# Decoder layer on one core: squares on ScalarE for a layer norm, transposes moved into the mix, the last two tiles summed apart

## The chip, the cores and the metric

One Trainium2 chip; the program runs on one of its cores. The time is the device time of one execution in microseconds (us). Five engines work side by side, each through its own list of instructions in order: TensorE (PE: matmuls and transposes), VectorE (DVE), ScalarE (ACT), GpSimd (POOL) and SyncE (SP), which issues the DMAs here. They wait for one another on semaphores: an instruction that finishes raises one, and a waiting instruction holds up all that stands behind it on its engine.

## What is computed

1024 tokens in 8 tiles of 128, width 256, in fp32. Three blocks, each behind a layer norm without weights, each added to the residual `x`:

```python
x = x + attn(layernorm(x))    # 16 heads, decayed linear attention, gated, times Wo
x = x + xattn(layernorm(x))   # softmax(q k^T) of the context, times layernorm(x)
x = x + ffn(layernorm(x))     # 2 shared + 4 of 16 routed experts
# layernorm: (x - mean) / sqrt(var + 1e-5), over the 256 columns of a token
# xattn: energy = q k^T; attention = softmax(energy); x_m = einsum('bln,bmn->blm', normed, attention)
# ffn: route by sigmoid(h @ gate.T), then silu(h gw^T) * (h uw^T), weighted, @ dw^T
```

## The kernel before

Most matmuls of fp32 numbers are done as three passes over numbers split into a high and a low part (`mm3`, L1354 to L1356). ScalarE makes the high parts, VectorE or GpSimd the low ones. The order on each engine is written out by hand; there is no scheduler.

The run has three stretches. The 16 heads of attention take the first 390 us. Then comes the transition: the rest of the attention's projection, the context attention, the norms ahead of it and behind it. The 18 experts fill the rest, and the sums are stored at the end.

The change touches the transition and the end. The names there:

- `project_last(h, u)` (L1568 for `h` = 1, L1354 to L1356 for `h` = 0) is the last projection. Unit `u` is two tiles, in its own PSUM bank `p_acc[u]` (banks 2 to 5). A finished unit raises `p_full`. Units 0 and 1 are half 0 of the tokens, units 2 and 3 half 1.
- `add_stats` on VectorE adds a unit to `x` (L1195, 512 columns) and takes the statistics of each tile (L979). `norm_factors` makes `rstd` and `nmr` out of these, in 14 small dependent steps (L934 to L974). `half_norm` writes the normed half (VectorE L985, ScalarE L588, two tiles each).
- `half_transpose(i, c)` on TensorE (L1365) turns half `c` of norm `i` round, and `half_out` on ScalarE (L596) copies it out of banks `2c` and `2c + 1`. Before the experts VectorE also makes the low part (`half_low`, L994). Norm 1 stands before the context attention, norm 2 before the experts.
- `energies(b)` on TensorE fills the bank `energy[b]`, which is bank 0, 1, 4 or 7; `context_max` on VectorE (L1023) and `context_exp` on ScalarE (L740, tiles 2b and 2b + 1, raising `x_exp`) read it. `context_soft` (L748) divides, `context_weights` (PE, L1416) turns round, `context_att` (ACT, L754) copies out.
- Bank 4 is both `energy[2]` and `p_acc[2]`. So `project_last(0, 2)` waits until the exponentials of tiles 4 and 5 have been read out of it: `pe.wait_ge(x_exp, 6)`.
- `mix(c, us)` (PE, L1350) multiplies the attention with the normed half `c`, into the units `us`. The router's logits and the experts' first matmuls (L1354 to L1356) need `half_low(2, 0)`.
- `rw_lo` (DVE, L1216) is the low part of the router's weights.
- At the end, `y_acc[u]` holds the experts' sums of two tiles; VectorE adds each to `x` (L1344), and SP stores it (L433).

Of the kernel before, what the change touches and what calls it, by code (L numbers as in the profile page):

```python
# [28 lines left out]
TT = T // P  # L29
# [98 lines left out]
def decoder_layer(nc, x_in, ctx_in, xw_in, xb_in, wb_in, bb_in, w_in, prm_in, wv_in, wo_in,  # L128
# [5 lines left out]
    with ctx:  # L134
# [3 lines left out]
        def sem(name):  # L138
            return ctx.enter_context(nc.semaphore(name))
# [103 lines left out]
        p_acc = bank[2:6]  # L243
        mix_acc = bank[4:8]
        energy = (bank[0], bank[1], bank[4], bank[7])

# [37 lines left out]
        obet_ready, dmask_ready = sem("obet_ready"), sem("dmask_ready")  # L284
        zeros_ready = sem("zeros_ready")
        r_full, r_score = sem("r_full"), sem("r_score")
        r_tok_full, r_tok_ready = sem("r_tok_full"), sem("r_tok_ready")
# [10 lines left out]
        def _(sp):  # L298
# [131 lines left out]
            load_route(E_ROUTED - 1, 1)  # L430
            for u in range(TT // 2):
                sp.wait_ge(y_added, u + 1)
                sp.dma_start(out[:, u * N:(u + 1) * N], x[:, u * N:(u + 1) * N]).then_inc(ld["out"], 16)  # L433
            sp.wait_ge(ld["out"], 16 * (TT // 2))

# [147 lines left out]
        def _(act):  # L583
# [276 lines left out]
            nc.scalar.activation(rw_hi, rw, ACT.Copy).then_inc(small_split, 1)  # L860
            context_soft(0)
            context_exp((4, 5))
            context_att(0)
            half_norm(1, 0)
            half_out(1, 0, xT)
            context_exp((6, 7))
            context_soft(1)
# [57 lines left out]
        def _(dve):  # L925
            steps = Steps(dve, dve_step, body=G * 15)

            def norm_factors(tiles, width, first=0):


                st = stats[:, 6 * first:6 * (first + tiles)].rearrange("p (t s) -> p s t", s=6)
                me, m2e, mo, m2o = st[:, 1, :], st[:, 2, :], st[:, 4, :], st[:, 5, :]
                c = slice(first, first + tiles)
                dif = steps.did(nc.vector.tensor_tensor(s_dif[:, c], me, mo, ALU.subtract))  # L934
                nc.vector.tensor_tensor(s_var[:, c], m2e, m2o, ALU.add)
                steps.after(dif)
                a = steps.did(nc.vector.scalar_tensor_tensor(
                    out=s_t[:, c], in0=s_dif[:, c], scalar=width / 4.0, in1=s_dif[:, c],
                    op0=ALU.mult, op1=ALU.mult))
                nc.vector.tensor_tensor(s_sum[:, c], me, mo, ALU.add)  # L940
                steps.after(a)
                a = steps.did(nc.vector.scalar_tensor_tensor(
                    out=s_var[:, c], in0=s_var[:, c], scalar=width * EPS, in1=s_t[:, c],
                    op0=ALU.add, op1=ALU.add))
                steps.after(a)
# [5 lines left out]
                def square_times(factor):  # L951
# [22 lines left out]
                return nc.vector.scalar_tensor_tensor(  # L974
                    out=nmr[:, c], in0=s_sum[:, c], scalar=-0.5, in1=rstd[:, c],
                    op0=ALU.mult, op1=ALU.mult)
# [223 lines left out]

            def norm_half(i, c):
                norm_factors(G, D, G * c).then_inc(ln_rstd, 1)
                half_norm(i, c)
# [3 lines left out]
            context_max(2)  # L1207
            add_stats((0, 1), p_full, p_acc, p_added)
            gated_out(g, k, 1)
            norm_half(1, 0)  # L1210
            context_max(3)
            add_stats((2, 3), p_full, p_acc, p_added)
            context_recip(1)
            norm_half(1, 1)
            dve.wait_ge(small_split, 2)
            nc.vector.tensor_tensor(rw_lo, rw, rw_hi.bitcast(F32), ALU.subtract).then_inc(r_lo_ready, 1)  # L1216
            add_stats((0, 1), x_mix_full, mix_acc, x_mixed)
            norm_half(2, 0)
            add_stats((2,), x_mix_full, mix_acc, x_mixed)
# [121 lines left out]
            for u in range(TT // 2):  # L1341
                dve.wait_ge(y_full, u + 1)
                xs = x[:, u * N:(u + 1) * N]
                nc.vector.tensor_tensor(xs, y_acc[u][:, :], xs, ALU.add).then_inc(y_added, 1)  # L1344


        @block.tensor
        def _(pe):
# [367 lines left out]
            def down(n, m, s, chunks=range(NCH)):  # L1716
# [8 lines left out]
                for c in chunks:  # L1725
                    if m == 1 and c == 1:

                        pe.wait_ge(u_prod, e_count(2, 0))
                    pe.wait_ge(e_lo, n * NCH + (c + 1 - NCH))
                    for t in range(G * c, G * (c + 1)):  # L1730
                        tt = slice(m % 2 * T + t * P, m % 2 * T + (t + 1) * P)
                        ins = mm3(y_acc[t // 2][:, (t % 2) * D:(t % 2 + 1) * D], act_hi[:, tt], act_lo[:, tt],
                                  hi[:, o:o + D], lo[:, o:o + D], m == 1 and t % 2 == 0, m == E_ALL, loose=True)
                        if m == E_ALL and t % 2:
# [110 lines left out]
```

## Time and profile before

| | |
|---|---|
| three runs | 575.11, 576.59, 576.62 us; median 576.59 |
| profiled execution | 574.93 us, span 573.1 us (first to last instruction) |
| busy shares of the span | PE 97%, DVE 75%, ACT 69%, POOL 51% |
| the transition | about 390 to 413.5 us of the span |
| the experts | 413.5 to 569.6 us |
| the end (last sums and stores) | 567.5 to 573.1 us |

All moments below are microseconds from the start of the span. A TensorE row's length overlaps the next row's start, since matmuls are pipelined: the step from start to start is what one costs. A plain fp32 matmul shows as two records, so a mix of 8 matmuls is x16.

### The profile page before, as it was taken

To read this page: it belongs to the slowest core of one execution; us is meant where nothing else is said; L and a number is where in the kernel's file an instruction comes from. 1 tells how busy PE (TensorE), PEld (TensorE's weight loads), DVE (VectorE), ACT (ScalarE), POOL (GpSimd) and SP (SyncE) were. 2 spreads that over 40 slices of the span, in tenths; PEclk is the share of its full clock that TensorE was granted. 3 is DMA by queue.
4 is the path that set the end of the run, shared out by engine and by line. 5 is a ranking of instruction groups with operands and counts; after the bars stand their busy time and mean duration, and the time that the engine had idled before them with its cause. 6 is when DMAs were issued, how large, how long until landed. Compare 5 with 4: busy or idle time off the path is not lost.

```text
span 573.1 us, 9971 instructions
## 1 busy us (share of the span) xinstructions
PE 554.8 (97%) x3406; PEld 487.2 (85%) x3406; DVE 428.9 (75%) x1046; ACT 396.9 (69%) x782; POOL 292.9 (51%) x194
## 2 busy tenths in 40 slices
PE   7889999999999999999999999989899999999997
PEld 4588899989989999899899898878678888888887
DVE  7679989988998999899989998988966633323333
ACT  3889988879879788788797887776654434333431
POOL 0445746736656567366565673420021665556552
PEclk9999999999999999999999999999999999999999
DMA  6312032032031130230212202210010433333321
GB/s 199 89 68 84 0 121 85 1 121 83 2 121 47 38 121 2 84 114 8 85 51 71 83 1 102 84 29 2 1 56 6 165 130 93 102 129 129 99 76 73
DMA packets 18002, 42.31 MB, mean 74 GB/s; under 512 B 4737, under 2 KB 6529, under 8 KB 17953
## 3 DMA queue, kind: packets, MB, share of 16 engines
q1 hardware_dynamic: 17952, 41.69, 21.8%
q8 instruction: 27, 0.44, 0.3%
q14 instruction: 23, 0.18, 0.1%
HBM read 40.47 MB, written 1.21 MB: 73 GB/s over the span
## 4 chain that ended last, share of the span: by engine, by line
PE 85%; DVE 8%; ACT 4%; issue 1%; DMA 1%; POOL 0%; SPq 0%; DVEq 0%; ACTq 0%; POOLq 0%
PE bank L1354 21%; PE bank L1356 20%; PE bank L1355 20%; PE bank L1350 14%; PE bank L1498 5%; PE bank L1486 4%; ACT tok L678 2%; DMA x<-in_x 1%; DVE stats L979 1%; DVE stats L1059 1%; ACT values L588 1%; DVE x L1195 1%; DVE x L1344 0%; DVE raw L1078 0%; DVE xT_lo L994 0%
## 5 line engine op out<-in xcount | busy, mean ns | idle before, releaser
L1354 PE MATMUL bank<-xT_lo,w_hi 128*128 128x512 f32 x320 | 133.2, 416 | 3.0 <-POOL w_lo L446 1.5
L1356 PE MATMUL bank<-xT_hi,w_hi 128*128 128x512 f32 x320 | 125.7, 393 | 0.0
L1355 PE MATMUL bank<-xT_hi,w_lo 128*128 128x512 f32 x320 | 125.1, 391 | 0.0
L466 POOL TENSOR_TENSOR gated_lo<-gated,gated_hi 128x512 fp32r<-128x512 f32 x30 | 38.7, 1290 | 116.3 <-ACT gated_hi L698 112.6
L678 ACT ACTIVATE tok<-bank,nmr,rstd 128x128 f32<-128x128 f32 x256 | 91.2, 504 | 2.0 <-DVE nmr L974 2.0
L1354 PEld LDWEIGHTS bank<-xT_lo,w_hi 128*128 128x128 f32 x320 | 60.2, 188 | 16.6 <-DVE conv L1078 3.2
L1356 PEld LDWEIGHTS bank<-xT_hi,w_hi 128*128 128x128 f32 x320 | 60.0, 188 | 13.5
L461 POOL TENSOR_TENSOR raw<-tap,raw 128x506 f32<-128x506 f32 x32 | 62.0, 1937 | 17.9 <-DVE raw L1078 13.9
L461 POOL TENSOR_TENSOR conv<-tap,conv 128x506 f32<-128x506 f32 x32 | 61.9, 1936 | 15.6 <-DVE conv L1078 15.6
L1355 PEld LDWEIGHTS bank<-xT_hi,w_lo 128*128 128x128 f32 x320 | 60.4, 189 | 9.0
L1059 DVE BATCH_NORM_STATS2 stats<-bank 128x6 f32<-128x128 f32 x256 | 56.3, 283 | 14.7 <-PE bank L1486 14.7
L1050 DVE TENSOR_TENSOR_SCAN decay<-obet,dmask 128x1536 f32<-128x1536 f32 x16 | 62.0, 3874 | 0.0
L1234 DVE TENSOR_TENSOR conv<-bank,tok 128x512 f32<-128x512 f32 x36 | 24.9, 690 | 43.8 <-PE bank L1356 43.6
L549 POOL TENSOR_TENSOR gate<-conv,tap 128x512 f32<-128x512 f32 x32 | 42.8, 1343 | 20.4 <-DVE conv L1234 13.2
L1242 DVE TENSOR_TENSOR gated_lo<-gate,gated_hi 128x512 fp32r<-128x512 f32 x32 | 23.6, 775 | 38.9 <-ACT gated_hi L857 38.6
L690 ACT ACTIVATE qk<-bank,prm 128x512 f32<-128x512 f32 x64 | 51.6, 846 | 0.0
L857 ACT ACTIVATE gated_hi<-gate 128x512 fp32r<-128x512 f32 x32 | 18.8, 626 | 46.7 <-PE bank L1356 43.0
L1078 DVE SCALAR_TENSOR_TENSOR raw<-bank,prm,raw 128x510 f32<-128x510 f32 x64 | 46.7, 742 | 5.6 <-ACT tap L646 4.4
L1350 PE MATMUL bank<-qk 128*128 128x256 f32 (+1 forms) x256 | 50.2, 329 | 0.5 <-DVE x L1111 0.3
L1078 DVE SCALAR_TENSOR_TENSOR conv<-bank,prm,conv 128x510 f32<-128x510 f32 x64 | 46.7, 742 | 4.5 <-ACT tap L646 3.4
L1350 PEld LDWEIGHTS bank<-qk 128*128 128x128 f32 x256 | 43.3, 190 | 5.6 <-issue 0.7
L1350 PE MATMUL bank<-probs,values 128*128 128x256 f32 (+1 forms) x256 | 47.0, 327 | 0.0
(186 smaller groups left out, 1398.1 us busy)
## 6 DMA issues: line engine op xcount, KB each, us to landing
obet<-obet_rows SPq DMA_DIRECT2D x16, 768.0 KB, 4.4
w_raw<-in_w SPq DMA_DIRECT2D x22, 384.0 KB, 5.0
tap<-route_rows SPq DMA_DIRECT2D x16, 512.0 KB, 4.2
w_raw<-in_w SPq DMA_DIRECT2D x12, 256.0 KB, 2.9
wv_raw<-in_wv SPq DMA_DIRECT2D x8, 256.0 KB, 4.7
wo_raw<-in_wo SPq DMA_DIRECT2D x8, 256.0 KB, 4.9
w_raw<-in_w SPq DMA_DIRECT2D x12, 128.0 KB, 2.1
x<-in_x SPq DMA_DIRECT2D x2, 512.0 KB, 4.7
```

The lines of the kernel that those rows point to most:

```text
L461: nc.gpsimd.tensor_tensor(y, r, y, ALU.add).then_inc(conv_done, 1)
L466: nc.gpsimd.tensor_tensor(gated_lo[:, cc], gated[:, c * N:(c + 1) * N], gated_hi[:, cc].bitcast(F32), ALU.subtract).then_inc(gated_lo_read ...
L549: nc.gpsimd.tensor_tensor(weighted(m, c), prod[:, two(m, c)], wbc[:, s * T + c * N:s * T + (c + 1) * N], ALU.mult).then_inc(e_weighted, 1)
L678: ins = nc.scalar.activation(tok[:, t * P:(t + 1) * P], t_ring[u][:, i * P:(i + 1) * P], ACT.Identity, scale=rstd[:, t:t + 1], bias=nmr[:, ...
L690: nc.scalar.activation(qk[:, u * N:(u + 1) * N], t_ring[u][:, :], ACT.Identity, scale=prm[:, o:o + 1], bias=prm[:, o + 1:o + 2]).then_inc( ...
L1050: nc.vector.tensor_tensor_scan(decay[:, :], obet[:, :], dmask[:, :], 0.0, ALU.mult, ALU.add).then_inc(decay_ready, 1)
L1059: ins = nc.vector.bn_stats(stats[:, 6 * t:6 * t + 6], t_ring[u][:, i * P:(i + 1) * P])
L1078: ins = nc.vector.scalar_tensor_tensor(out=y, in0=r, scalar=prm[:, o + 3 - back:o + 4 - back], in1=y, op0=ALU.mult, op1=ALU.add)
L1350: return nc.tensor.matmul(o, l, r, start=start, stop=stop)
L1354: nc.tensor.matmul(o, l_hi, r_lo, start=start, stop=False, skip_group_check=loose)
L1355: nc.tensor.matmul(o, l_lo, r_hi, start=False, stop=False, skip_group_check=loose)
L1356: return nc.tensor.matmul(o, l_hi, r_hi, start=False, stop=stop, skip_group_check=loose)
```

## The change

In four parts.

1. The first half of norm 1 takes its sums another way. VectorE adds tile by tile (256 columns) and lets the same instruction give the sum of the row. ScalarE then squares the deviations of each tile and sums those (`accum_out`), into the spent buffer `decay`. `norm_factors` needs 10 steps instead of 14 for that half. The four squares stand on ScalarE in front of `context_exp((4, 5))`. `context_exp((6, 7))` moves to the other side of `half_norm(1, 0)`, before `half_out(1, 0)`.
2. TensorE does `half_transpose(2, 0)` between the two units of `mix(1, ...)`, where it stood behind both.
3. `rw_lo` moves on VectorE from behind `half_norm(1, 1)` to behind `half_norm(2, 0)`.
4. The last expert writes tiles 6 and 7 to two banks of their own (0 and 1). VectorE adds the other experts' sums of these tiles to `x` beforehand, then sums and stores three pairs and two single tiles in place of four pairs.

```diff
+        LAST_SUMS = ((0, 2, y_acc[0]), (2, 2, y_acc[1]), (4, 2, y_acc[2]), (6, 1, bank[0]), (7, 1, bank[1]))
@@ SP
-            for u in range(TT // 2):
-                sp.wait_ge(y_added, u + 1)
-                sp.dma_start(out[:, u * N:(u + 1) * N], x[:, u * N:(u + 1) * N]).then_inc(ld["out"], 16)
+            for n, (t, w, _) in enumerate(LAST_SUMS):
+                sp.wait_ge(y_added, n + 1)
+                sp.dma_start(out[:, t * D:(t + w) * D], x[:, t * D:(t + w) * D]).then_inc(ld["out"], 16)
@@ ScalarE
             context_soft(0)
+            for t in range(G):
+                act.wait_ge(p_added, t // 2 + 1)
+                nc.scalar.activation(decay[:, t * D:(t + 1) * D], x[:, t * D:(t + 1) * D], ACT.Square, scale=-float(D),
+                                     bias=s_sum[:, t:t + 1], accum_out=s_var[:, t:t + 1]).then_inc(x_squared, 1)
             context_exp((4, 5))
             context_att(0)
             half_norm(1, 0)
+            context_exp((6, 7))
             half_out(1, 0, xT)
-            context_exp((6, 7))
@@ VectorE
+            def add_sums(us, full, banks, drained):
+                for u in us:
+                    dve.wait_ge(full, u + 1)
+                    for j in range(2):
+                        t = 2 * u + j
+                        xs = x[:, t * D:(t + 1) * D]
+                        ins = nc.vector.scalar_tensor_tensor(out=xs, in0=banks[u][:, j * D:(j + 1) * D], scalar=1.0,
+                                                             in1=xs, op0=ALU.mult, op1=ALU.add,
+                                                             accum_out=s_sum[:, t:t + 1])
+                    ins.then_inc(drained, 1)
...
-            add_stats((0, 1), p_full, p_acc, p_added)
+            add_sums((0, 1), p_full, p_acc, p_added)
             gated_out(g, k, 1)
-            norm_half(1, 0)
+            norm_half(1, 0, True)
...
             norm_half(1, 1)
+            add_stats((0, 1), x_mix_full, mix_acc, x_mixed)
+            norm_half(2, 0)
             dve.wait_ge(small_split, 2)
             nc.vector.tensor_tensor(rw_lo, rw, rw_hi.bitcast(F32), ALU.subtract).then_inc(r_lo_ready, 1)
-            add_stats((0, 1), x_mix_full, mix_acc, x_mixed)
-            norm_half(2, 0)
...
+            dve.wait_ge(e_down, E_ALL - 1)
+            xs = x[:, (TT - 2) * D:TT * D]
+            steps.after(steps.did(nc.vector.tensor_tensor(xs, y_acc[3][:, :], xs, ALU.add)))
+            for n, (t, w, y) in enumerate(LAST_SUMS):
+                dve.wait_ge(y_full, n + 1)
+                xs = x[:, t * D:(t + w) * D]
+                nc.vector.tensor_tensor(xs, y[:, 0:w * D], xs, ALU.add).then_inc(y_added, 1)
@@ TensorE
-            mix(1, (2, 3))
+            mix(1, (2,))
             half_transpose(2, 0)
+            mix(1, (3,))
```

The following fences list instructions in the order in which an engine has them, with the semaphores that each waits for. First ScalarE, in the transition, before: `obet` and `wv_hi` are the router's weights, `gate` holds the attention, `small` its maxima and sums, `values` the normed tokens.

```order
L860 ACTIVATE wv_hi<-obet 128x32 [waits ld_router]
L748 ACTIVATE gate<-gate,small 128x256 [waits x_recip]
L748 ACTIVATE gate<-gate,small 128x256 x3
L740 ACTIVATE gate,small<-bank,small 128x256 [waits x_max] x2
L754 ACTIVATE attT<-bank 128x512 [waits x_attT_full] x2
L588 ACTIVATE values<-x,nmr,rstd 128x256 [waits ln_rstd]
```

And ScalarE at the same place in the changed kernel, whose lines are numbered a little higher:

```order
L864 ACTIVATE wv_hi<-obet 128x32 [waits ld_router]
L752 ACTIVATE gate<-gate,small 128x256 [waits x_recip]
L752 ACTIVATE gate<-gate,small 128x256 x3
L868 ACTIVATE decay,nw<-x,nw 128x256 [waits p_added] x4
L744 ACTIVATE gate,small<-bank,small 128x256 [waits x_max] x2
L758 ACTIVATE attT<-bank 128x512 [waits x_attT_full] x2
L592 ACTIVATE values<-x,nmr,rstd 128x256 [waits ln_rstd]
```

Four squares, which wait for VectorE's sums, have come in ahead of the exponentials of tiles 4 and 5. No table load has come with them: both kernels have six.

TensorE in the changed kernel, from `project_last(1, 1)` to `project_last(0, 2)`; this stretch is the same before, apart from line numbers:

```order
L1599 MATMUL bank<-wo_raw,gated 128x256 [waits c_drained]
L1599 MATMUL bank<-wo_raw,gated 128x256
L1381 MATMUL bank<-probs,values 128x256 [waits c_drained]
L1381 MATMUL bank<-probs,values 128x128
L1381 MATMUL bank<-probs,values 128x256
L1381 MATMUL bank<-probs,values 128x128
L1385 MATMUL bank<-wo_lo,gated_hi 128x256 [waits t_drained,x_exp,gated_lo_ready,wo_lo_ready]
```

Nothing moved here: the last row's wait for `x_exp` is the one on the exponentials of tiles 4 and 5.

TensorE around the mix of half 1 before (`ident,values` are transposes, `attT,qk` the mix, the last row is the router):

```order
L1365 MATMUL bank<-ident,values 128x128 [waits ln_norm_dve,ln_norm_act]
L1365 MATMUL bank<-ident,values 128x128 x7
L1350 MATMUL bank<-attT,qk 128x256 [waits x_exp,x_attT_ready,ln_out]
L1350 MATMUL bank<-attT,qk 128x256 x7
L1365 MATMUL bank<-ident,values 128x128 [waits ln_norm_dve,ln_norm_act]
L1365 MATMUL bank<-ident,values 128x128 x7
L1354 MATMUL bank<-xT_lo,wv_hi 16x512 [waits r_lo_ready,ln_split]
```

And in the changed kernel:

```order
L1396 MATMUL bank<-ident,values 128x128 [waits ln_norm_dve,ln_norm_act]
L1396 MATMUL bank<-ident,values 128x128 x7
L1381 MATMUL bank<-attT,qk 128x256 [waits x_exp,x_attT_ready,ln_out]
L1381 MATMUL bank<-attT,qk 128x256 x3
L1396 MATMUL bank<-ident,values 128x128 [waits ln_norm_dve,ln_norm_act]
L1396 MATMUL bank<-ident,values 128x128 x7
L1381 MATMUL bank<-attT,qk 128x256 [waits x_exp,x_attT_ready,ln_out]
L1381 MATMUL bank<-attT,qk 128x256 x3
L1385 MATMUL bank<-xT_lo,wv_hi 16x512 [waits r_lo_ready,ln_split]
```

Four of the eight matmuls of the mix now stand between the second norm's transposes and the router.

## Rows read from the trace of the kernel before

**Rows 1.** Page, chain that ended last: shares of the span by engine.
```profile
PE 85%; DVE 8%; ACT 4%; issue 1%; DMA 1%; POOL 0%; SPq 0%; DVEq 0%; ACTq 0%; POOLq 0%
```

**Rows 2.** Waits of TensorE, 389 to 445 us: total us, times, longest.
```profile
PE bank L1354 <- DVE xT_lo L994: 1.8, 2, 1.6
```

**Rows 3.** Chain that ended last, 389 to 445 us: start, length, what.
```profile
398.91 1.20 DVE x L1195 x2
...
409.64 1.10 ACT values L588 x2
```

**Rows 4.** Timeline of TensorE: start, length, line, operation, [idle before <-releaser].
```profile
393.53 0.36 PE L1354 MATMUL bank<-wo_lo,gated_hi 128*128 128x256 f32 x1
...
398.66 1.09 PE L1365 MATMUL bank<-ident,values 128*128 128x128 f32 x8
...
406.97 3.72 PE L1350 MATMUL bank<-attT,qk 128*128 128x256 f32 x16 [0.84 <-ACT qk L596]
410.78 1.09 PE L1365 MATMUL bank<-ident,values 128*128 128x128 f32 x8
413.51 0.40 PE L1354 MATMUL bank<-xT_lo,wv_hi 128*16 128x512 f32 x1 [1.64 <-DVE xT_lo L994]
...
419.03 1.03 PE L1365 MATMUL bank<-ident,values 128*128 128x128 f32 x8
```

**Rows 5.** Timeline of ScalarE, 390 to 401.7 us, and one later row.
```profile
390.54 1.71 ACT L748 ACTIVATE gate<-gate,small 128x256 f32<-128x256 f32 x4 [1.40 <-DVE small L1029]
392.15 0.45 ACT L740 ACTIVATE gate<-bank,small 128x256 f32<-128x256 f32 x1
...
392.60 0.45 ACT L740 ACTIVATE gate<-bank,small 128x256 f32<-128x256 f32 x1
392.96 0.19 ACT L740 ACTIVATION_READ_ACCUMULATOR gate<-bank,small 128x1 f32 x1
...
417.26 1.10 ACT L588 ACTIVATE values<-x,nmr,rstd 128x256 f32<-128x256 f32 x2 [0.16 <-DVE nmr L974]
```

**Rows 6.** Timeline of VectorE in the transition.
```profile
391.64 0.69 DVE L1195 TENSOR_TENSOR x<-bank,x 128x512 f32<-128x512 f32 x1 [0.35 <-PE bank L1568]
392.50 0.69 DVE L1195 TENSOR_TENSOR x<-bank,x 128x512 f32<-128x512 f32 x1 [0.17 <-PE bank L1568]
...
398.83 1.27 DVE L1195 TENSOR_TENSOR x<-bank,x 128x512 f32<-128x512 f32 x2
...
404.54 0.19 DVE L1216 TENSOR_TENSOR wv_lo<-obet,wv_hi 128x32 fp32r<-128x32 f32 x1
404.64 1.28 DVE L1195 TENSOR_TENSOR x<-bank,x 128x512 f32<-128x512 f32 x2
```

**Rows 7.** Single lines: duration in ns, min/median/max.
```profile
L1078 DVE SCALAR_TENSOR_TENSOR conv<-bank,prm,conv x64: 727/745/751, 18.5 to 338.2; 128x510 f32<-128x510 f32 x32, 128x508 f32<-128x508 f32 x32
L1023 DVE TENSOR_REDUCE small<-bank x8: 411/414/425, 377.4 to 398.5; 128x1 f32<-128x256 f32 x8
L748 ACT ACTIVATE gate<-gate,small x8: 491/492/508, 390.5 to 402.9; 128x256 f32<-128x256 f32 x8
L740 ACT ACTIVATION_READ_ACCUMULATOR gate<-bank,small x8: 186/202/220, 387.5 to 401.1; 128x1 f32 x8
```

**Rows 8.** The end: last sums and stores.
```profile
566.54 0.39 PE L1354 MATMUL bank<-w_lo,gated_hi 128*128 128x256 f32 x1
567.55 2.79 DVE L1344 TENSOR_TENSOR x<-bank,x 128x512 f32<-128x512 f32 x4 [1.66 <-PE bank L1356]
568.27 2.44 SPq L433 DMA_DIRECT2D out_x<-x  x4
```

**Rows 9.** DMA issues at the end, and of the 128 KB loads: KB each, us to landing.
```profile
out_x<-x SPq DMA_DIRECT2D x4, 256.0 KB, 2.4
...
w_raw<-in_w SPq DMA_DIRECT2D x12, 128.0 KB, 2.1
```

**Rows 10.** One stretch of the stores: us, busy of engines, clock, DMA share, GB/s.
```profile
571.50:571.75 0.25, 0.00 (x0) 0.00 (x0) 0.00 (x0) 0.00 (x0) 0.00 (x0) 1.00 1.03 377
```

More of the change, by code:

```diff
@@ L285, in decoder_layer @@
         zeros_ready = sem("zeros_ready")
+        x_squared = sem("x_squared")
         r_full, r_score = sem("r_full"), sem("r_score")
@@ L430, in _ @@
             load_route(E_ROUTED - 1, 1)
-            for u in range(TT // 2):
-                sp.wait_ge(y_added, u + 1)
-                sp.dma_start(out[:, u * N:(u + 1) * N], x[:, u * N:(u + 1) * N]).then_inc(ld["out"], 16)
-            sp.wait_ge(ld["out"], 16 * (TT // 2))
+            for n, (t, w, _) in enumerate(LAST_SUMS):
+                sp.wait_ge(y_added, n + 1)
+                sp.dma_start(out[:, t * D:(t + w) * D], x[:, t * D:(t + w) * D]).then_inc(ld["out"], 16)
+            sp.wait_ge(ld["out"], 16 * len(LAST_SUMS))
         @block.gpsimd
@@ L926, in _, with norm_factors @@
             steps = Steps(dve, dve_step, body=G * 15)
-            def norm_factors(tiles, width, first=0):
-                st = stats[:, 6 * first:6 * (first + tiles)].rearrange("p (t s) -> p s t", s=6)
-                me, m2e, mo, m2o = st[:, 1, :], st[:, 2, :], st[:, 4, :], st[:, 5, :]
+            def norm_factors(tiles, width, first=0, squared=False):
                 c = slice(first, first + tiles)
[L934 to L944, printed above, removed]
+                if squared:
+                    a = steps.did(nc.vector.tensor_scalar(s_var[:, c], s_var[:, c], 1.0 / width ** 2, width * EPS,
+                                                          ALU.mult, ALU.add))
+                else:
+                    st = stats[:, 6 * first:6 * (first + tiles)].rearrange("p (t s) -> p s t", s=6)
+                    me, m2e, mo, m2o = st[:, 1, :], st[:, 2, :], st[:, 4, :], st[:, 5, :]
+                    dif = steps.did(nc.vector.tensor_tensor(s_dif[:, c], me, mo, ALU.subtract))
+                    nc.vector.tensor_tensor(s_var[:, c], m2e, m2o, ALU.add)
+                    steps.after(dif)
+                    a = steps.did(nc.vector.scalar_tensor_tensor(
+                        out=s_t[:, c], in0=s_dif[:, c], scalar=width / 4.0, in1=s_dif[:, c],
+                        op0=ALU.mult, op1=ALU.mult))
+                    nc.vector.tensor_tensor(s_sum[:, c], me, mo, ALU.add)
+                    steps.after(a)
+                    a = steps.did(nc.vector.scalar_tensor_tensor(
+                        out=s_var[:, c], in0=s_var[:, c], scalar=width * EPS, in1=s_t[:, c],
+                        op0=ALU.add, op1=ALU.add))
                 steps.after(a)
@@ L974, in norm_factors @@
                 return nc.vector.scalar_tensor_tensor(
-                    out=nmr[:, c], in0=s_sum[:, c], scalar=-0.5, in1=rstd[:, c],
+                    out=nmr[:, c], in0=s_sum[:, c], scalar=-1.0 / width if squared else -0.5, in1=rstd[:, c],
                     op0=ALU.mult, op1=ALU.mult)
@@ L1199, in add_stats, with norm_half @@
                 steps.after(steps.did(ins))
-            def norm_half(i, c):
-                norm_factors(G, D, G * c).then_inc(ln_rstd, 1)
+            def add_sums(us, full, banks, drained):
[8 more added lines that the diff above has]
+                    ins.then_inc(drained, 1)
+            def norm_half(i, c, squared=False):
+                if squared:
+                    dve.wait_ge(x_squared, G)
+                norm_factors(G, D, G * c, squared).then_inc(ln_rstd, 1)
                 half_norm(i, c)
@@ L1340, in _ @@
                     act_low(r * 2 + (7 + s), 7 + s)
[L1341 to L1344, printed above, removed]
+            dve.wait_ge(e_down, E_ALL - 1)
[5 more added lines that the diff above has]
+                nc.vector.tensor_tensor(xs, y[:, 0:w * D], xs, ALU.add).then_inc(y_added, 1)
         @block.tensor
@@ L1731, in down @@
                         tt = slice(m % 2 * T + t * P, m % 2 * T + (t + 1) * P)
-                        ins = mm3(y_acc[t // 2][:, (t % 2) * D:(t % 2 + 1) * D], act_hi[:, tt], act_lo[:, tt],
-                                  hi[:, o:o + D], lo[:, o:o + D], m == 1 and t % 2 == 0, m == E_ALL, loose=True)
-                        if m == E_ALL and t % 2:
+                        own = m == E_ALL and t >= TT - 2
+                        last = m == (E_ALL - 1 if t >= TT - 2 else E_ALL)
+                        y = bank[t - TT + 2][:, 0:D] if own else y_acc[t // 2][:, (t % 2) * D:(t % 2 + 1) * D]
+                        ins = mm3(y, act_hi[:, tt], act_lo[:, tt], hi[:, o:o + D], lo[:, o:o + D],
+                                  own or (m == 1 and t % 2 == 0), own or last, loose=True)
+                        if m == E_ALL and (own or t % 2):
                             ins.then_inc(y_full, 1)
```

## The prediction, as put on record before the run

> **What bounds the kernel now.** I read the page's chain first: TensorE holds 85% of it [rows 1], so a change pays where TensorE idles or waits. The waits of TensorE in the transition came next: the longest single one is 1.6 us, for VectorE's low part of the second norm [rows 2]. Then the chain over that stretch: in it VectorE's sums at 398.91 lead to ScalarE's normed tokens of norm 2 at 409.64 [rows 3]. Last the timelines of the engines there.
>
> The reader is to see two things. From 398.83 to 410.29 VectorE goes from one step of the norms to the next without a gap, and this chain ends in the transposes at 410.78; then TensorE idles 1.64 us until 413.51, when the router starts [rows 4]. And TensorE reaches the last projection's transposes at 398.66 with no idle before them: up to there it is itself the bound. From 413.51 on it is nearly gapless, so what shifts the router shifts the end by the same amount.
>
> I sum against the profiled execution's 574.93 us, span 573.1 and 1.83 around it. The median of the three runs is 1.66 above that; I add the sum to the median.
>
> **Part 1, the sums and squares.** They take 4 statistics, 4 steps and nothing of the projections from VectorE. What counts is what they put ahead of other work on ScalarE. Before, the exponentials of tiles 4 and 5 start at 392.15, at a step of 0.45 us, and end with the second accumulator read at 393.15 (392.96 + 0.19) [rows 5]. TensorE needs that at 393.53, where `project_last(0, 2)` starts with no idle shown [rows 4]. So the slack of this wait is 0.38 us. Now the squares stand in front, and these wait for VectorE's sums.
>
> VectorE's tile sum has no row of its own. A scalar_tensor_tensor of 510 columns takes 0.745 us; an add of 512 takes 0.68 to 0.69 and a pass over 256 columns 0.414 [rows 6, 7], 0.27 less. That gives 0.47 for a tile sum, 0.9 for a pair since neighbours overlap a little. For its accumulator I add 0.1 a pair, half of the 0.2 that ScalarE's accumulator read takes, part of it overlapped [rows 7]: 1.0 a pair. Bounds: 0.83 (two passes of 0.414, accumulator free) and 1.34 (0.47 + 0.20 each, nothing overlapped). The first pair starts at 391.64 as the add does now and ends at 392.64; the second bank is full at 392.50 [rows 6], so the second pair ends at 393.64.
>
> VectorE has no accumulator read in this trace. The Trainium skill (VectorE: DVE Perf Modes, Two Vector instructions with no wait between them) says that an op which also writes out its accumulator is two instructions, the main one and the read. By it the pair costs some 1.1 to 1.3 and the time below grows by about 0.2; by the passes alone it costs 0.83 and the time shrinks by 0.3.
>
> A square reads SBUF with a pointer operand like L748, 0.492 us [rows 7], and carries a read like the exponentials: step 0.45 + 0.02 = 0.47 us. Bounds 0.41 (L748's own step, (1.71 - 0.49) / 3) [rows 5] and 0.69 (0.49 + 0.20). Squares 1 and 2 run 392.65 to 393.60; squares 3 and 4 wait for the second pair and start at 393.66 and 394.13; the exponentials follow at 394.60 and end 1.0 us later as they do now: 395.60. **TensorE then waits from 393.53 to about 395.62, 2.1 us, where it waited for nothing.** Behind the waiting matmul stand `project_last(0, 2)` and `(0, 3)`, the attention's transposes, `energies(3)`, `project_last(1, 2)` and `(1, 3)`, and the first norm's transposes: 5.1 us of work up to 398.66 [rows 4], all 2.1 us later. VectorE waits for the last projections, ScalarE for the attention's transposes. The sum of the second half's last unit can start at 398.66 + 2.1 + 0.02 = 400.78.
>
> What absorbs part of it: before, that unit's add was itself late, since VectorE was busy. The two adds last 1.27 from 398.83, one lasts 0.68, so the second starts at 399.42 [rows 6]. The delay that reaches VectorE's chain is 400.78 - 399.42 = 1.36 us. The first half's norm is no longer in front of it: four statistics, a norm's 14 steps and two normed tiles take VectorE from 400.10 to 404.54 now, 4.4 us [rows 6]; the shorter form starts when the squares end, near 394.7, and so ends by 399.1.
>
> The price of the moved `context_exp((6, 7))` is nothing: its maxima come with `energies(3)`, near 399.5, and `half_out` has nothing to copy before TensorE's first transposes, behind 400.76.
>
> **Part 3, the router's low part.** It leaves VectorE's chain: its row starts at 404.54 and the next at 404.64 [rows 6], so -0.1 us. Behind `norm_half(2, 0)` it stands in VectorE's slack before the copies of the transposes. The normed half for norm 2 is then 1.36 - 0.1 = 1.26 us late.
>
> **Part 2, the transposes amid the mix.** The mix of half 1 takes 3.7 us [rows 4]; TensorE starts it 2.1 us later, near 409.1, and its first unit ends near 410.9. The transposes wait for ScalarE's normed tokens (409.64 + 1.10 [rows 3] + 1.26 = 412.0), 1.1 us. Then the second unit (1.8 us) lies where TensorE now idles 1.64 us: the transposes take 0.9, so it ends near 414.7. VectorE's low part is ready at 413.51 + 1.26 = 414.77. The move alone gains nothing: before, the mix ended (406.97 + 3.72 = 410.69) as the tokens came (410.74), so the transposes start no earlier without it in front, and from tokens to router the way is VectorE's and ScalarE's as before. **Router at +1.26 us.**
>
> Does the second half follow? The last unit of the mix is now done at 414.7, not before, so its add starts some 1.4 us later than at 413.38. ScalarE's tokens of `half_norm(2, 1)` end at 417.26 + 1.10 = 418.36 [rows 5], then near 419.75. TensorE reaches their transposes at 419.03 + 1.26 = 420.29 [rows 4]. That cover is 0.5 us; if it is gone, the excess comes on top.
>
> **Part 4, the end.** The sum of the other experts for tiles 6 and 7 (0.69 us) starts when expert 17 is done, about 566.66 (the last expert starts at 566.54), and ends before the first sum's 567.55, in VectorE's idle 1.66 us [rows 8]. Uncovered, it would cost up to 0.6. The first three sums keep their pace of 0.70. The fourth was over at 567.55 + 2.79 = 570.34; two of 256 columns at a step of 0.36 and 0.414 long end at 570.42. The last store has 128 KB instead of 256: loads of that size land in 2.1 us, the stores in 2.4 [rows 9], 0.3 less. But the stores run back to back at 377 GB/s [rows 10], 0.7 us for 256 KB, as fast as VectorE makes them, so two halves end about where one whole did. I take -0.1 us, bounds -0.3 and +0.2.
>
> **Sum.** 1.36 - 0.1 - 0.1 = +1.16 us, 576.1 for the profiled execution. On the median: 576.59 + 1.16 = 577.7 us.
>
> With all low bounds (pair 0.83, square 0.41) the exponentials end at 395.16, the wait is 1.65 and the sum 1.65 - 0.74 - 0.1 - 0.3 = +0.5. With all high bounds (1.34 and 0.69) they end at 396.76, the wait is 3.25 and the sum 3.25 - 0.74 - 0.1 + 0.2 = +2.6. The 0.74 is what VectorE's lateness absorbs (399.42 - 398.68).
>
> **The rivals.**
> *A, the wait doesn't decide.* If the exponentials were done by about 394.3, TensorE's wait would vanish in the 0.74 us that VectorE now takes beyond the last projection, and the parts would give what is open: VectorE's chain 0.74 earlier, 0.1 for the router's part, the gap of 1.64 filled by the mix. Then the tokens of norm 2 are there at 409.9, the router starts at 412.7, and with the end's -0.1 the sum is -0.94: 575.65 us. For it: VectorE's gapless chain is real. Against it: even the cheapest bounds end the exponentials at 395.16. It breaks even where the wait is 0.94 us.
>
> *B, the accumulators cost in full.* If each tile sum is followed by a read that nothing overlaps, and each square too, the wait is the high bound's 3.25 us: 3.25 - 0.74 - 0.1 - 0.1 = +2.31, 578.9 us. For it: each exponential has such a read on ScalarE [rows 7]. Against it: there the read starts 0.36 after its exponential (392.60 to 392.96) and the next exponential 0.45 after it (392.15 to 392.60), so a read adds only 0.09 to a step [rows 5]. It passes +0.3% at a wait of about 2.7 us.
>
> *C, the second half falls behind.* With the last unit of the mix late, `half_norm(2, 1)` could reach TensorE after 420.29. It decides from 0.5 us of delay beyond the 1.4; 0.5 more than that gives 578.2 us. Against it: its steps are the same as now.
>
> **How the numbers follow.** About 0.3%, 1.7 us, is what a measurement of this kernel can tell from no change. Forecast 0.65, A 0.1, B 0.18, C 0.07. The forecast's own range is 577.0 to 578.7. The range reaches to A below and to B above: 575.6 to 579.0. Slower by over 0.3% (above 578.3): nearly all of B, half of C and a fifth of the forecast, 0.16 + 0.03 + 0.12, less what the runs' scatter takes back: 0.27. Faster by over 0.3% (below 574.9) needs A with a gain at the end of 0.8 more than I count, or something not seen here: 0.07. The rest, 0.66, is within.
>
> **What would show it.** Right: in the changed kernel's timeline TensorE's first matmul of `project_last(0, 2)` has some 2 us of idle before it, released by the exponentials on ScalarE; the squares stand between L748's and the exponentials' rows; a new idle time of about 1 us stands before the transposes of norm 2; and none before the router, which starts near 414.8. Wrong: no idle at `project_last(0, 2)`, or a router earlier than 413.5. A square or a tile sum longer than 0.69 us, or an accumulator read of VectorE, would point to B; idle before the transposes of half 1 of norm 2 to C. At the end, a span that ends more than 0.3 us nearer to or farther from the last sum than now would undo part 4's estimate.

## The result, and the profile after

| | median | runs |
|---|---|---|
| before | 576.50 us | 22, 574.98 to 578.12 |
| changed | 578.09 us | 22, 576.39 to 579.70 |

The ratio is 1.0030 with an interval of 1.0019 to 1.0040: slower, by 1.7 us on 576.5. The forecast was 577.7 us (+1.16); the measured median lies 0.4 above it and inside the range. The profiled execution took 576.48 us (span 574.7) against 574.93 (573.1): +1.55.

The runs of every kernel here fall into groups some 1.6 us apart by the mean granted clock of the run, so single medians wander between groups; below I compare the runs at full clock (0.998 and above). In that group the changed kernel takes 576.48 us (7 runs) and the one before 575.07 (8): +1.41 us.

Where does it come from? First the waits of TensorE from 389 to 447 us in the changed kernel: releaser, total, times, longest in us.

```profile
PE bank L1385 <- ACT gate L744: 1.8, 1, 1.8
...
PE bank L1396 <- ACT values L592: 1.4, 1, 1.4
...
PE bank L1385 <- DVE xT_lo L1007: 0.2, 1, 0.2
```

The 1.6 us for VectorE's low part [rows 2] has shrunk to 0.2. At the top stands a wait that was not there: for ScalarE's exponentials (L744). The timeline of TensorE shows the place of each; the columns are start, length, line, tiles, shapes, and the idle time before the row with its releaser.

```profile
395.69 0.36 PE L1385 MATMUL bank<-wo_lo,gated_hi 128*128 128x256 f32 x1 [1.80 <-ACT gate L744]
...
400.66 1.04 PE L1396 MATMUL bank<-ident,values 128*128 128x128 f32 x8
...
412.14 1.09 PE L1396 MATMUL bank<-ident,values 128*128 128x128 f32 x8 [1.39 <-ACT values L592]
413.07 1.89 PE L1381 MATMUL bank<-attT,qk 128*128 128x256 f32 x8
414.87 0.40 PE L1385 MATMUL bank<-xT_lo,wv_hi 128*16 128x512 f32 x1
...
420.39 1.03 PE L1396 MATMUL bank<-ident,values 128*128 128x128 f32 x8
```

Everything ahead of the transition is 0.11 us later in this execution than in the one before (VectorE's first sum at 391.75 against 391.64), and I take that off. `project_last(0, 2)` starts at 395.58 instead of 393.53 [rows 4]: 2.05 us late. The first norm's transposes come at 400.55 instead of 398.66, the router at 414.76 instead of 413.51, +1.25. The 1.64 us of idle ahead of the router is filled by the mix's second unit (413.07). But 1.39 us of idle has appeared one piece earlier, before the transposes at 412.14: the tokens are what is late, and the piece that waits for them now stands ahead of the mix's second unit instead of behind it. At 420.39 there is no idle: the second half follows.

Why the exponentials are late: ScalarE's timeline (start, length, line, operation, tiles).

```profile
392.57 0.51 ACT L868 ACTIVATE decay<-x,nw 128x256 f32<-128x256 f32 x1 [0.21 <-DVE x L1221]
...
393.07 0.49 ACT L868 ACTIVATE decay<-x,nw 128x256 f32<-128x256 f32 x1
...
394.55 0.45 ACT L744 ACTIVATE gate<-bank,small 128x256 f32<-128x256 f32 x1
...
395.35 0.19 ACT L744 ACTIVATION_READ_ACCUMULATOR gate<-bank,small 128x1 f32 x1
```

Four squares at a step of 0.50 run from 392.57 to 394.55; the two exponentials, at 392.15 and 392.60 before [rows 5], follow and end at 395.54. VectorE, same columns:

```profile
391.75 0.42 DVE L1221 SCALAR_TENSOR_TENSOR x<-bank,x 128x256 f32<-128x256 f32 x1 [0.35 <-PE bank L1599]
392.11 0.08 DVE L1221 DVE_READ_ACCUMULATOR x<-bank,x 128x1 f32 x1
392.11 0.42 DVE L1221 SCALAR_TENSOR_TENSOR x<-bank,x 128x256 f32<-128x256 f32 x1
392.45 0.08 DVE L1221 DVE_READ_ACCUMULATOR x<-bank,x 128x1 f32 x1
...
400.86 0.69 DVE L1208 TENSOR_TENSOR x<-bank,x 128x512 f32<-128x512 f32 x1 [0.17 <-PE bank L1599]
```

A pair of tile sums takes 0.78 us (391.75 to 392.45 + 0.08). The add of half 1's last unit starts at 400.75 after the offset; in its gapless chain before, it started at 399.42 [rows 6].

The end, VectorE and SyncE's issues of stores (SPq), with the last expert's start ahead:

```profile
567.90 0.39 PE L1385 MATMUL bank<-w_lo,gated_hi 128*128 128x256 f32 x1
568.03 0.69 DVE L1371 TENSOR_TENSOR x<-bank,x 128x512 f32<-128x512 f32 x1 [0.78 <-PE bank L1387]
568.98 2.69 DVE L1375 TENSOR_TENSOR x<-bank,x 128x512 f32<-128x512 f32 x5 [0.26 <-PE bank L1387]
569.69 2.65 SPq L437 DMA_DIRECT2D out_x<-x  x5
```

The last expert is 1.25 us late (567.90 - 0.11 - 566.54 [rows 8]), the same as the router. The first store is issued 1.79 us behind the last expert's start, where it was 1.73. The sums end at 571.67; the last store is issued only at 571.89 (569.69 + 2.65 less its own 0.45), behind the one ahead of it. What comes after is in the windows: stretch, length, busy time of PE, PEld, DVE, ACT and POOL, granted clock, DMA share, GB/s.

```profile
570.50:571.50 1.00, 0.47 (x5) 0.26 (x3) 1.00 (x3) 0.00 (x0) 0.00 (x0) 1.00 0.98 365
571.50:572.25 0.75, 0.00 (x0) 0.00 (x0) 0.16 (x1) 0.00 (x0) 0.00 (x0) 1.00 1.02 371
...
572.50:573.00 0.50, 0.00 (x0) 0.00 (x0) 0.00 (x0) 0.00 (x0) 0.00 (x0) 1.00 1.05 348
573.00:573.25 0.25, 0.00 (x0) 0.00 (x0) 0.00 (x0) 0.00 (x0) 0.00 (x0) 1.00 0.98 316
```

The DMA engines are busy without a gap until the last bytes, and the last part, in the main the two stores of 128 KB, flows slower: 348 and 316 GB/s, where the stores ran at 377 [rows 10]. From the last expert's start to the end of the span it is 6.80 us (574.7 - 567.90), and was 6.56 (573.1 - 566.54), although the last sum ends no later behind that start than before (3.77 us against 3.80).

### The profile page after: what moved, and what is told of

Its sections match the earlier page's. It is cut to its first block, busy times and chain, and to the rows that moved or that the text cites. A ratio compares the mean times of both kernels' runs of the same rounds, so it can differ in the third digit from the quotient of the medians.

```text
span 574.7 us, 9981 instructions
## 1 busy us (share of the span) xinstructions
PE 554.6 (96%) x3406; PEld 487.3 (85%) x3406; DVE 429.0 (75%) x1046; ACT 398.6 (69%) x790; POOL 292.5 (51%) x194
## 4 chain that ended last, share of the span: by engine, by line
PE 86%; DVE 7%; ACT 4%; issue 1%; DMA 1%; POOL 0%; DVEq 0%; SPq 0%; ACTq 0%; POOLq 0%
PE bank L1385 21%; PE bank L1387 20%; PE bank L1386 20%; PE bank L1381 14%; PE bank L1529 5%; PE bank L1517 4%; ACT tok L682 2%; DMA x<-in_x 1%; DVE stats L1072 1%; DVE stats L992 1%; ACT values L592 1%; PE bank L1599 0%; DVE raw L1091 0%; DVE x L1375 0%; ACT decay L868 0%
```

## The experiments

Theory: the wait for the exponentials costs +1.4 us, part 2 with part 3 gives about nothing, and the cut end costs instead of gaining. Rivals: the tile sums or squares cost by themselves; the split mix costs or gives; the end gives a little. Times are medians at full clock with the number of runs, the difference is from the kernel before on the same chip (575.02, 574.89 and 574.88 us on the three chips), the ratio is over all runs compared.

| kernel | us (runs) | difference | ratio |
|---|---|---|---|
| exponentials first | 574.69 (4) | -0.33 | 1.0000 [0.9987, 1.0013] |
| the end alone | 575.22 (3) | +0.20 | 1.0006 [0.9995, 1.0017] |
| squares alone | 576.38 (5) | +1.36 | 1.0025 [1.0013, 1.0037] |
| exponentials first, old end | 574.41 (6) | -0.48 | 0.9990 [0.9978, 1.0001] |
| the end with one last store | 574.99 (5) | +0.10 | 0.9997 [0.9984, 1.0010] |
| mix split and router's part | 574.80 (6) | -0.09 | 0.9998 [0.9986, 1.0010] |
| squares that nobody uses | 576.80 (3) | +1.91 | 1.0047 [1.0033, 1.0061] |
| changed, old end | 576.19 (2) | +1.31 | 1.0033 [1.0018, 1.0048] |
| exponentials between | 575.14 (4) | +0.26 | 1.0005 [0.9994, 1.0016] |

The split mix alone (part 2; expected: no change) gave no time, since its execution timed out; part 2 was run with part 3.

**Exponentials first.** The changed kernel with one line moved:

```diff
             context_soft(0)
+            context_exp((4, 5))
             for t in range(G):
                 ...                        # the four squares
-            context_exp((4, 5))
```

> The changed kernel with the exponentials of tiles 4 and 5 ahead of the four squares on ScalarE, nothing else moved. Theory (the loss is TensorE's wait for these exponentials): no idle before project_last(0, 2); the squares' last read ends 0.6 us later than in the changed kernel (near 395.2), so VectorE's second add of half 1 starts near 399.1 in place of 400.86, the router near 413.1 in place of 414.87; time 1.7 us under the changed kernel, and with the end's +0.2 some 0.2 us under the kernel before (ratio 0.9990 to 1.0000). Rival 1 (the squares and accumulating sums themselves cost the time, wherever they stand): stays 1.2 to 1.7 us over the kernel before (ratio above 1.002). Rival 2 (the mix's second unit in front of the router costs): router not before 414.0, ratio 1.001 or more.

Measured: -0.33 us. The wait for L744 is gone from TensorE's list. Its timeline and ScalarE's:

```profile
398.54 1.04 PE L1396 MATMUL bank<-ident,values 128*128 128x128 f32 x8
...
410.34 1.09 PE L1396 MATMUL bank<-ident,values 128*128 128x128 f32 x8 [1.39 <-ACT values L592]
...
413.08 0.40 PE L1385 MATMUL bank<-xT_lo,wv_hi 128*16 128x512 f32 x1
```

```profile
394.95 0.19 ACT L869 ACTIVATION_READ_ACCUMULATOR decay<-x,nw 128x1 f32 x1
```

The transposes are back at 398.54 and the router at 413.08. The squares are still all there (the last ends at 395.14) and hold up nothing on this path. So their place in ScalarE's order costs, not the squares and sums themselves.

**The end alone.** The kernel before with part 4's hunks only.

> The kernel before with only the changed end (last two tiles' sums apart, five stores). Theory from the two traces (SyncE's fourth issue takes 0.45 us against a sum's step of 0.34, so the last store starts 0.2 us after its sum; the sum made ahead delays the first by 0.07): +0.2 us, ratio 1.0003, last store issued 0.2 us or more after the last sum ends. My prediction's estimate: -0.1 us. Rival (the longer end in the changed kernel was scatter of one execution): 0.0, last issue within 0.05 us of the last sum's end.

Measured +0.20. VectorE and SyncE:

```profile
569.36 2.69 DVE L1348 TENSOR_TENSOR x<-bank,x 128x512 f32<-128x512 f32 x5 [0.26 <-PE bank L1360]
...
570.08 2.66 SPq L434 DMA_DIRECT2D out_x<-x  x5
```

The five sums take 2.69 us, 0.10 less than four did [rows 8], where the forecast had 0.08 more (570.42 against 570.34); the end still comes later. The last issue starts 0.24 behind the last sum (570.08 + 2.66 - 0.45 = 572.29 against 572.05). So part 4 alone costs what the prediction had as its high bound. Over all runs its interval includes no change, but the traces bear the sign out: from the last expert's start to the end of the span it is 6.73 to 6.81 us in the three executions with five stores and 6.56 to 6.65 in the seven with the old end.

**Squares alone.** The kernel before with part 1 only.

> The kernel before with only part 1 (tile sums with accumulators, squares ahead of the exponentials of tiles 4 and 5). Theory: TensorE starts project_last(0, 2) 2.05 us late, as in the changed kernel; but the mix of half 1 is whole again, ends 2.05 us late (412.7) and holds the second norm's transposes, whose tokens are 1.35 late: router +2.0 us, ratio 1.0035. So part 2 would have given 0.7 us back. Rival 1 (the form costs): +1.3 to +1.5, as in the changed kernel without its end. Rival 2 (the split mix made the loss): 0.0 to +0.5.

Measured +1.36; I had expected more, since part 2 was to give some of it back. Its timeline (this execution is 1.74 us later ahead of the transition):

```profile
397.31 0.36 PE L1381 MATMUL bank<-wo_lo,gated_hi 128*128 128x256 f32 x1 [1.80 <-ACT gate L743]
...
410.38 3.72 PE L1377 MATMUL bank<-attT,qk 128*128 128x256 f32 x16 [0.84 <-ACT qk L599]
413.93 1.04 PE L1392 MATMUL bank<-ident,values 128*128 128x128 f32 x8
416.61 0.40 PE L1381 MATMUL bank<-xT_lo,wv_hi 128*16 128x512 f32 x1 [1.64 <-DVE xT_lo L1006]
```

The same wait of 1.80. The mix's step is 3.55 us (410.38 to 413.93), not its length of 3.72 which I had used: so TensorE comes to the transposes about when the tokens do, and they start at 412.19 after the offset against 412.03 in the changed kernel, 0.1 of it for lack of part 3. The router is at 416.61 - 1.74 = 414.87, against 414.76 with parts 2 and 3. My expectation erred, the forecast's "the move alone gains nothing" held.

**Exponentials first, old end.** The first experiment's edit with part 4 undone.

> The changed kernel with the exponentials of tiles 4 and 5 ahead of the squares, and with the end of the kernel before. Theory (the wait cost 1.3 to 1.5 us, the end 0.2, the rest of the change gains a little): the stretch up to the router as in the first run of this order, router 0.45 us earlier than before, and no loss at the end: 0.4 to 0.5 us under the kernel before, ratio 0.9992; its fastest executions near 574.5 us against 575.0 before. Rival 1 (the squares' form costs by itself): not under the kernel before.

Measured -0.48, the fastest of all; its six runs (574.36 to 574.61) lie under all 18 of the kernel before in this group (574.77 to 575.09), though over all runs the ratio's interval just reaches 1.

```profile
412.98 0.40 PE L1381 MATMUL bank<-xT_lo,wv_hi 128*16 128x512 f32 x1
```

The router is at 412.98, or 413.04 with this execution's offset of 0.06 taken off, 0.47 earlier than in [rows 4]: the whole -0.48.

**The end with one last store.** Part 4's sums with the stores as before; against the end alone:

```diff
-            for n, (t, w, _) in enumerate(LAST_SUMS):
-                sp.wait_ge(y_added, n + 1)
+            for n, (t, w) in enumerate(((0, 2), (2, 2), (4, 2), (6, 2))):
+                sp.wait_ge(y_added, n + 1 if n < 3 else 5)
```

> The kernel before with the changed end's sums (tiles 6 and 7 apart, the other experts' sum made ahead) but the four stores of before, the last one for both tiles after the second sum. Theory (SyncE's issue of the fifth store is what costs): last issue right behind the last sum, which ends 0.0 to 0.1 us later than before: time 0.0 to +0.1 us, 0.1 to 0.2 under the run with five stores (575.2 at its fastest). Rival (the sum made ahead, which delays the first sum, costs): as with five stores, +0.2 us.

Measured +0.10, half of the +0.20; the intervals over all runs don't part the two. VectorE and SyncE, and three stretches of the stores:

```profile
569.30 2.68 DVE L1348 TENSOR_TENSOR x<-bank,x 128x512 f32<-128x512 f32 x5 [0.26 <-PE bank L1360]
...
570.02 2.32 SPq L434 DMA_DIRECT2D out_x<-x  x4
```

```profile
572.50:573.00 0.50, 0.00 (x0) 0.00 (x0) 0.00 (x0) 0.00 (x0) 0.00 (x0) 1.00 1.01 348
573.00:573.25 0.25, 0.00 (x0) 0.00 (x0) 0.00 (x0) 0.00 (x0) 0.00 (x0) 1.00 1.10 410
573.25:573.50 0.25, 0.00 (x0) 0.00 (x0) 0.00 (x0) 0.00 (x0) 0.00 (x0) 1.00 1.01 352
```

The fourth issue now starts with the last sum's end (570.02 + 2.32 - 0.34 = 572.00 against 571.98), and the last stretches of the stores flow at 348, 410 and 352 GB/s, a mean of some 365 where the changed kernel has 337 (348 and 316); a whole pair, too, falls to 348 for a while. The first store is still issued 1.79 us behind the last expert, as in the changed kernel. An estimate for the five stores, with the DMA engines taken as busy throughout, so that the end follows from the first store's start and the rate: 0.06 later, and 256 KB at some 337 instead of 377 GB/s, 0.08. That makes 0.14 of the 0.20. But this run takes away the fifth issue and the small stores together, so how much of the 0.10 between them is SyncE's late issue and how much the slower rate was not separated.

**Mix split and router's part.** The kernel before with parts 2 and 3.

> The kernel before with parts 2 and 3 only (the second norm's transposes between the units of the mix; the router's low part later). Theory: the transposes wait for the tokens, which come 0.1 us earlier without the router's part in front: -0.1 us, within 0.1; a wait for ScalarE's tokens of some 1.6 us stands before the transposes in place of the 1.64 before the router. Rival 2 (the second unit of the mix in front of the router costs): +0.5 us or more. Rival (it gains by filling the idle 1.64 us): -0.5 or better.

Measured -0.09.

```profile
410.58 1.09 PE L1365 MATMUL bank<-ident,values 128*128 128x128 f32 x8 [1.72 <-ACT values L588]
...
413.32 0.40 PE L1354 MATMUL bank<-xT_lo,wv_hi 128*16 128x512 f32 x1
```

The idle of 1.64 before the router has become one of 1.72 before the transposes, for the tokens. This execution is 0.10 earlier ahead of the transition, so the router comes 0.09 earlier: part 3's 0.1, and nothing for part 2.

**Squares that nobody uses.** The kernel before, with four more squares and no other edit; their sums go into a spare buffer:

```diff
             context_soft(0)
+            for t in range(G):
+                act.wait_ge(p_added, t // 2 + 1)
+                nc.scalar.activation(decay[:, t * D:(t + 1) * D], x[:, t * D:(t + 1) * D], ACT.Square, scale=-float(D),
+                                     bias=xb[:, 0:1], accum_out=spare[:, t:t + 1])
             context_exp((4, 5))
```

> The kernel before with four squares on ScalarE ahead of the exponentials of tiles 4 and 5, waiting for the first half's adds as in the changed kernel, whose results nobody uses; VectorE's statistics, norm and order as before. It computes the same output. Theory (the loss is the place of the squares ahead of these exponentials): TensorE starts project_last(0, 2) about 1.9 us late (the adds of 512 columns end at 392.33 and 393.19, the exponentials near 395.4), and the time is +1.2 to +1.5 us, its fastest executions near 576.4 against 575.0. Rival 1 (the accumulating form on VectorE and the shorter norm cost): +0.3 or less.

Measured +1.91, over the +1.2 to +1.5 that I expected, from three runs 0.8 us apart (at the next lower clock group 578.21 against 576.49, +1.72); the router is 1.74 later after the offset of 0.06.

```profile
395.55 0.36 PE L1359 MATMUL bank<-wo_lo,gated_hi 128*128 128x256 f32 x1 [1.72 <-ACT gate L741]
```

```profile
400.72 0.69 DVE L1200 TENSOR_TENSOR x<-bank,x 128x512 f32<-128x512 f32 x1 [0.17 <-PE bank L1573]
...
403.25 0.18 DVE L1034 RECIPROCAL small<-small 128x4 f32<-128x4 f32 x1 [0.53 <-ACT gate L741]
```

The wait and the late add, without any other part of the change: the wait is enough. At the router it costs 0.49 more than in the changed kernel (1.74 against 1.25). The row of the reciprocal names the reason for most of it: `context_exp((6, 7))` still stands behind `half_out(1, 0)`, which waits for the late transposes, so VectorE stands idle for 0.53 before its reciprocal. That starts at 403.19 after the offset, against 402.79 in the changed kernel, 0.40 later; the other 0.1 is part 3's. So the move of `context_exp((6, 7))`, which I had priced at nothing, saves these 0.40. No run moves it alone.

**Changed, old end.** The changed kernel with part 4 undone.

> The changed kernel with the end of the kernel before (parts 1 to 3 together). Theory: the wait of 2.05 us reaches the router as +1.25 and nothing else adds: its executions at full clock near 576.2 us against 575.0 before, +1.2 to +1.3 us (ratio 1.0022), 0.2 under the changed kernel. Rival (the end's cost in the changed kernel was part of the transition's): +1.45, as the changed kernel. In executions whose mean granted clock is below 0.998 the time is 1.6 us higher in either kernel.

Measured +1.31 from only two runs (from five runs at the next lower clock, 577.52 against 576.45, +1.07); its router is 1.24 later, as in the changed kernel. With the end's +0.20 that makes 1.51 for a measured 1.41, 0.10 apart.

**Exponentials between.** The same, with the exponentials in the middle of the squares:

```diff
             for t in range(G):
+                if t == 2:
+                    context_exp((4, 5))
                 ...
-            context_exp((4, 5))
```

> As the changed kernel with the end of before, but the exponentials of tiles 4 and 5 between the second and the third square. Dose and answer: these exponentials end near 394.5 in place of 395.5, so TensorE's wait is 1.0 us in place of 2.05. Theory (the first 0.75 of the wait is covered, since VectorE is not free earlier anyway; the router's part gives 0.1): VectorE's second add starts 0.25 to 0.3 us later than before, router +0.15 to +0.2, time +0.1 to +0.2 us (executions at full clock near 575.1 to 575.2). Rival (the loss is in proportion to the wait): +0.6. Rival 1 (the form costs wherever the exponentials stand): +1.2.

Measured +0.26, a little over the +0.1 to +0.2 expected and well under the +0.6 of a loss in proportion to the wait.

```profile
394.55 0.36 PE L1382 MATMUL bank<-wo_lo,gated_hi 128*128 128x256 f32 x1 [0.82 <-ACT gate L743]
...
413.72 0.40 PE L1382 MATMUL bank<-xT_lo,wv_hi 128*16 128x512 f32 x1
```

```profile
399.71 0.69 DVE L1208 TENSOR_TENSOR x<-bank,x 128x512 f32<-128x512 f32 x1 [0.17 <-PE bank L1596]
```

Half the wait, and the time follows: idle of 0, 0.82 and 1.80 us goes with -0.48, +0.26 and +1.31. This execution is 0.04 earlier ahead of the transition; with that, `project_last(0, 2)` starts 1.06 later than in [rows 4], and the add that started at 399.42 [rows 6] starts at 399.75, 0.33 later. So 0.73 of 1.06 us was absorbed, where the forecast had 0.74, and 0.33 less part 3's 0.1 fits the router's 0.25 (413.76 against 413.51).

## Why the prediction was right

**The mechanism and its size.** Step "TensorE waits 2.1 us at `project_last(0, 2)`": measured 2.05 from start to start (the row's idle says 1.80, because the row before it is drawn longer than its step: in the kernel before it overlaps this one by 0.24). The unused squares and the two other places of the exponentials show that this wait makes the kernel slower, and that the squares and sums by themselves do not.

**Three inputs were off and nearly cancelled, which is luck.** A pair of tile sums took 0.78 us, not 1.0, and lies under my low bound of 0.83; a square's step was 0.50, not 0.47. The exponentials ended at 395.43 after the offset, forecast 395.60: the squares, one behind the other without a gap, set that end, and they started 0.2 earlier than forecast (392.46 against 392.65). But TensorE started 0.15 us behind that end (395.69 against 395.54), where I had put 0.02; the same 0.15 stands in the runs with the squares alone, the unused squares and the exponentials between. So the slack was not 0.38 us: the exponentials ended 2.28 later (395.43 against 393.15 [rows 5]) and TensorE started 2.05 later, which leaves 0.23. The forecast had the exponentials' end 0.17 too late and this hand-over 0.13 too short; side by side they gave 2.1 for a measured 2.05. The rule I had weighed (the Trainium skill, VectorE: DVE Perf Modes, Two Vector instructions with no wait between them) says that the accumulator is read by an instruction of its own. The trace agrees: DVE_READ_ACCUMULATOR has rows of 0.08 us. But each lies over the next sum's start and adds nothing to the step of some 0.35 (391.75 to 392.11, where the next sum starts). The time that I had worked out by it, +0.2, did not come.

**What absorbs it.** The add at 400.75 (forecast 400.78), the router at 414.76 (forecast 414.77). The 0.74 us of cover was read from VectorE's gapless chain, and the run with half the wait shows it at 0.73.

**Parts 2 and 3.** Nothing and -0.1 were forecast, -0.09 was measured for both together. The idle moved from the router to the transposes, as step "the transposes wait for ScalarE's normed tokens" had it, 1.39 for a forecast 1.1: I had used the mix's length where the step counts.

**The end is the term that was mis-sized.** "I take -0.1 us" was +0.20 by its own run. VectorE's five sums took 2.69 us, where I had worked out 2.87, so the sums are not what failed. The first of them comes 0.07 later behind the last expert than before (568.98 - 567.90 against 567.55 - 566.54); this goes with the sum made ahead, 1.07 to 1.08 in the four executions that have it and 1.00 to 1.01 in the others; why, no run separates. Then "two halves end about where one whole did" is the step that failed: the stretches of the halves move at 316 to 348 GB/s, and I had worked with the rate of whole pairs. Nor did a half land 0.3 us sooner, as I had taken from the loads: 2.4 us for 256 KB, 2.5 for 128 KB (2.4 in the other two executions with five stores).

```profile
out_x<-x SPq DMA_DIRECT2D x3, 256.0 KB, 2.4
out_x<-x SPq DMA_DIRECT2D x2, 128.0 KB, 2.5
```

The issues, 0.33 to 0.45 us each on SyncE, were not in my sum either: the last one comes 3.99 us behind the last expert's start (571.89 - 567.90), where it was 3.83. How the loss divides between issue, rate and first store stays open.

The sum was 1.16; with +0.20 at the end it would have been 1.46, against 1.41 measured. Other pairs of kernels put the end lower: +0.10 (changed against changed with the old end) and +0.15 (the same with the exponentials first).

**The rivals.** A, the wait doesn't decide, fell here, and became true when the exponentials went first. Then it gave -0.48 with the old end, not the -0.84 that A has without its gain there: in that run the squares end only at 395.1, and `context_max(3)` stands ahead of the add on VectorE. B fell with the cheap reads. C was not seen: no idle at 420.39.

**Open.** How the end's loss divides, as said. And whether the wait makes drops of the clock commoner (last section), which would move the medians (+1.6) farther apart than the runs at full clock (+1.41).

## What to carry to other kernels

Work that is moved to an engine with room is not paid for by that engine's busy share but by what then stands behind it in its order: look at what the next instruction there releases, and how much slack that has, with the time of the hand-over taken off (here 0.23 us, not the 0.38 between the rows, for 2.3 us of squares and their wait). Let the instruction that another engine waits for go first: that one moved line turned +1.31 into -0.48. When the last transfer is cut in two, do not work out the end from the last sum alone: the first transfer's start, one more issue and the rate of the smaller pieces belong in the sum (here they cost 0.1 to 0.2 us together, and which of them does was not parted).

## What the runs showed that I had not expected

The groups of runs 1.6 us apart go with short drops of TensorE's granted clock. The run with the unused squares was profiled with one. The windows' columns are as above:

```profile
414.00:415.00 1.00, 0.00 (x0) 0.00 (x0) 1.00 (x2) 1.00 (x3) 0.00 (x0) 1.00 0.00 0
415.00:416.00 1.00, 0.69 (x3) 0.28 (x4) 0.96 (x3) 0.98 (x3) 0.00 (x0) 0.76 0.00 0
416.00:418.00 2.00, 2.00 (x6) 1.05 (x5) 1.83 (x11) 1.11 (x1) 0.00 (x0) 0.50 0.00 0
418.00:419.00 1.00, 1.00 (x4) 0.71 (x4) 0.83 (x6) 0.00 (x0) 0.00 (x0) 0.53 0.00 0
419.00:421.00 2.00, 2.00 (x10) 1.65 (x9) 0.75 (x3) 1.15 (x3) 1.14 (x1) 1.00 0.00 0
```

After idle of 1.64 us ahead of the router the granted clock falls to 0.50, which is 1.2 GHz, for most of the time from 415.5 to 419 us, and from 416 to 418 us 6 matmuls run, where the kernel before has 11 there. From the router to the second half's transposes it takes 7.09 us (415.31 to 422.40), where it took 5.52 [rows 4]: 1.57 us lost, one step between the groups. In the profiled execution of the kernel before, the same idle [rows 4] was followed by a clock of 1.00. So this idle does not always bring a drop.

Nor is the drop tied to the transition. Four other executions were profiled in the same group (the end alone, the squares alone, the changed kernel with the old end, the end with one last store), and in them it lies in the attention, between 26 and 50 us; for three of them, the 1.64 us of idle ahead of the router is followed by 1.00. The end alone:

```profile
44.00:46.00 2.00, 1.45 (x6) 1.36 (x7) 1.97 (x4) 2.00 (x7) 2.00 (x2) 0.66 0.00 0
46.00:50.00 4.00, 4.00 (x18) 3.10 (x17) 3.37 (x1) 3.69 (x8) 4.00 (x2) 0.74 0.00 0
```

Idle of 1.49 and 0.74 us stands ahead of it there, and the kernel before has the same idle there at a clock of 1.00. What decides was not found.

Runs one step lower still were 6 of 22 for the changed kernel, 4 of 11 for it with the old end and 4 of 12 with the unused squares, against 2 of 22 for the kernel before and 0 or 1 of 12 for the kernels without the long wait. But the squares alone, which have the wait, had 0 of 12, and no such run was profiled. So whether the wait makes drops commoner is not settled.
